# Two decoder layers: every value chunk of the second cross attention by three rounded products, and a new order of key products, first maxima and shifts

**Profile.** How to read it: one execution, slowest core, us unless ns; L and a number is a source line. 1 busy time by engine, 2 the same in 40 slices (tenths; PEclk the granted TensorE clock), 3 DMA queues, 4 the chain that set the end, 5 groups by cost and what they waited for, 6 DMA issues and landing times.

```text
span 197.0 us, 4039 instructions; the slowest of 8 cores (195.3 to 197.0 us)
## 1 busy us (share of the span) xinstructions
PE 183.5 (93%) x1650; PEld 148.1 (75%) x1650; DVE 114.6 (58%) x218; ACT 113.7 (58%) x193; POOL 60.8 (31%) x81
## 2 busy tenths in 40 slices
PE   0897979899999999999999999999999999999994
PEld 0785967678888888887888779778668677668774
DVE  4139777977966646673222344665797894770051
ACT  3136466578778777667699467352222555656632
POOL 7801047995314332242244514322600000000010
PEclk9999999999999999999999999999999999999999
DMA  5999990000000000000000000000000000000000
GB/s 86 286 319 326 254 310 32 7 0 0 2 0 3 0 0 0 3 0 0 0 0 3 2 0 0 3 0 0 2 3 0 0 3 3 3 0 7 0 3 13
DMA packets 3602, 8.25 MB, mean 42 GB/s; under 512 B 800, under 2 KB 1312, under 8 KB 3584
## 3 DMA queue, kind: packets, MB, share of 16 engines
q1 hardware_dynamic: 3440, 7.93, 13.6%
q10 hardware_dynamic: 144, 0.07, 0.1%
HBM read 7.92 MB, written 0.07 MB: 41 GB/s over the span
## 4 chain that ended last, share of the span: by engine, by line
PE 80%; DVE 12%; issue 3%; ACT 2%; POOL 1%; DMA 1%; DVEq 0%; POOLq 0%
PE ps L1223 6%; PE ps L1091 5%; PE ps L690 5%; PE ps L622 5%; PE ps L615 5%; PE ps L683 5%; PE ps L685 5%; PE ps L616 5%; PE ps L684 5%; PE ps L534 3%; PE ps L357 3%; DVE pmax L554 3%; PE ps L1276 3%; PE ps L760 2%; PE ps L1314 2%
## 5 line engine op out<-in xcount | busy, mean ns | idle before, releaser
L663 POOL TENSOR_TENSOR p_lo<-pT,p_hi 125x448 fp32r<-125x448 f32 x20 | 23.8, 1191 | 40.9 <-ACT p_hi L659 40.9
L630 ACT ACTIVATE pT<-ps 125x448 f32<-125x448 f32 x48 | 26.2, 545 | 13.6 <-PE ps L622 12.6
L659 ACT CAST p_hi<-pT 125x448 fp32r<-125x448 f32 x48 | 27.2, 568 | 1.4
L561 DVE TENSOR_REDUCE pmax<-ps 128x1 f32<-128x500 f32 x30 | 19.9, 675 | 11.7 <-PE ps L534 11.6
L663 DVE TENSOR_TENSOR p_lo<-pT,p_hi 125x448 fp32r<-125x448 f32 x28 | 18.4, 659 | 12.3 <-ACT p_hi L659 11.9
L326 POOL TENSOR_TENSOR rstd<-mv,neg_half 128x1 f32<-128x1 f32 x6 | 3.4, 561 | 67.2 <-DVE mv L309 67.2
L652 ACT ACTIVATE pT<-ps 125x2016 f32<-125x2016 f32 x8 | 14.8, 1852 | 12.3 <-PE ps L1223 12.3
L1125 DVE TENSOR_REDUCE pmax<-ps 112x1 f32<-112x500 f32 x30 | 18.5, 672 | 4.7 <-PE ps L1091 4.6
L615 PE MATMUL ps<-q_lo,c_hi 96*125 96x448 f32 x48 | 18.2, 379 | 0.0
L683 PE MATMUL ps<-p_hi,cv_hi 125*97 125x448 f32 x48 | 17.7, 370 | 0.1
L622 PE MATMUL ps<-q_hi,c_hi 97*125 97x448 f32 x48 | 17.7, 369 | 0.0
(11 more groups left out here) (201 smaller groups left out, 364.4 us busy)
## 6 DMA issues: line engine op xcount, KB each, us to landing
ctxa<-in_ctx SPq DMA_DIRECT2D x2, 594.0 KB, 10.0
full<-in_full SPq DMA_DIRECT2D x1, 535.0 KB, 12.8
sa_wq<-in_sa_wq SPq DMA_DIRECT2D x2, 256.0 KB, 4.9
sa_wk<-in_sa_wk SPq DMA_DIRECT2D x1, 512.0 KB, 7.2
sa_wv<-in_sa_wv SPq DMA_DIRECT2D x1, 512.0 KB, 7.9
sa_wo<-in_sa_wo SPq DMA_DIRECT2D x1, 512.0 KB, 9.5
ca_wq<-in_ca_wq SPq DMA_DIRECT2D x1, 512.0 KB, 13.3
ca_wo<-in_ca_wo SPq DMA_DIRECT2D x1, 512.0 KB, 16.9
```

The costliest lines, as they stand in the source:

```text
L630: act.activation(pT[g % DEPTH], ps[0:KP, 2 + g % 3, 0:HS], ACT.Exp, scale=scale).then_inc(sem(n + ".p"), 1)
L659: act.copy(p_hi[g % DEPTH][:, :], pT[g % DEPTH][:, :]).then_inc(sem("ca0.ph"), 1)
L663: eng.tensor_tensor(p_lo[g % DEPTH][:, :], pT[g % DEPTH][:, :], p_hi[g % DEPTH][:, :].bitcast(F32), ALU.subtract).then_inc(sem("ca0" + sig ...
```

**Old kernel.**

- median of 3 runs: 198.22 us (198.22 to 198.44)
- the profiled execution, its time: 198.75 us
- its span on the slowest core (core 1): 197.0 us
- TensorE (PE) busy: 183.5 us, 93%
- VectorE (DVE), ScalarE (ACT), GpSimd (POOL) busy: 58%, 58%, 31%
- granted TensorE clock, mean of each core: 0.999 to 1.0
- self-attention's value products start, query products start: 131.59, 136.86 us
- first pair of maxima, first scores of `cross1_pe` start: 138.17, 151.50 us
- an fp32 value chunk in the loop, from its start to the next pair: 0.63 us (138.59 to 139.22)
- two rounded value chunks in a row, pitch: 0.36 us (123.61 to 123.97)

**Computes.**

```python
# x: 16 x 56 x 128, ctx_768: 16 x 1500 x 96; 16 heads; fp32
x = layer0(x, ctx_768)      # self-attention, cross attention (head size 64), gated MLP
# layer 1, head size 8:
h = layernorm(x, ln1_w, ln1_b)
q, k, v = split(h @ qkv_w + qkv_b)
x = x + softmax(mask(q @ k.T * scale)) @ v @ proj_w + proj_b     # causal and padding mask
h = layernorm(x, ln2_w, ln2_b)
q = h @ q_w + q_b
k = enc @ k_w + k_b                                              # enc = ctx_768
v = enc @ v_w + v_b
x = x + softmax(mask(q @ k.T * scale)) @ v @ out_w + out_b
x = x + gelu(layernorm(x, ln3_w, ln3_b) @ mlp1_w + mlp1_b) @ mlp2_w + mlp2_b
```

**Modification.** All value blocks are made by three rounded products a chunk. Between the transposes of the self-attention's probabilities stand two key products each instead of three, and the self-attention's value products come in two halves, each waiting for its own half of the probabilities, with no key products directly in front. Key block 7 is made while the fourth layer norm runs; block 8 has one product before the first pair of maxima and one behind each of the pairs 0 to 4. Both first shifts come behind the last pair, on TensorE and on VectorE. In the first step of `cross1_pe` one of two groups of idle products is left out. Some banks change hands, and the copies on ScalarE and GpSimd are reordered to match. `values_weights_dve` and `values_weights_pool` are written a second time word for word and `value_product_pe` is added; nothing calls the latter (these are left out below).

```diff
-KEY_BANKS = (3, 6, 4, 2, 5, 5, 5, 2, 6)
+KEY_BANKS = (3, 6, 4, 2, 5, 5, 5, 2, 5)
-VALUE_BANKS = (7, 4, 4, 3, 5, 4)
-ROUNDED_VALUES = (0, 1)
+VALUE_BANKS = (7, 4, 4, 3, 4, 5)
...
                 scores1_step_pe(pe, p)
-                if p == 0:
-                    keep_clock_pe(pe, VALUE_SUMS[0], PAIR_CLOCK)
                 maxima1_slot_pe(pe, slots_at(p)[0])
                 if p == 0:
                     keep_clock_pe(pe, VALUE_SUMS[0], PAIR_CLOCK)
...
                     negated1_dve(dve, 0, slice(0, 2))
-                if k == 2 * NB + 1:
-                    first_shift1_dve(dve, 0, slice(0, 2))
             dve.wait_ge(*upto("ca1.free", maxima(1, 0)))
             negated1_dve(dve, 0, slice(2, 3))
+            first_shift1_dve(dve, 0, slice(0, 2))
             first_shift1_dve(dve, 1, slice(2, 3))
...
                     pe.wait_ge(*upto("ca1.qr", 2))
-                    pe.wait_ge(*upto("keys.f", 9))
                 first_pair1_pe(pe, k)
-                if k == 0:
-                    values_chunk_pe(pe, 2, (3,))
-                elif k < 5:
-                    values_chunk_pe(pe, 3, (k - 1,))
+                if k < 2:
+                    values_chunk_pe(pe, 2, (k + 2,))
+                elif k < 6:
+                    values_chunk_pe(pe, 3, (k - 2,))
                 else:
-                    values_chunk_pe(pe, 4, (k - 5,))
+                    if k == 6:
+                        pe.wait_ge(*upto("vals.done", 3))
+                    values_chunk_pe(pe, 4, (k - 6,))
+                if k < 5:
+                    keys_pe(pe, 8, (k + 1,))
+            values_chunk_pe(pe, 4, (3,))
+            pe.wait_ge(*upto("keys.f", 8))
             first_shift1_pe(pe, 0, slice(0, 2))
+            pe.wait_ge(*upto("keys.f", 9))
+            values_chunk_pe(pe, 5, range(PB))
             pe.wait_ge(*upto("vals.done", 4))
-            values_chunk_pe(pe, 5, range(PB))
             first_shift1_pe(pe, 1, slice(2, 3))
             maxima1_slot_pe(pe, 0)
...
-                if i in ROUNDED_VALUES:
-                    pe.matmul(dst, c_hi[b][0:ONE + 1, keys], v_wr[:, 1, :], start=True, stop=False)
-                    pe.matmul(dst, c_lo[b][:, keys], v_wr[0:C, 0, :], start=False, stop=False)
-                    mm = pe.matmul(dst, c_hi[b][0:ONE + 1, keys], v_wr[:, 0, :], start=False, stop=True)
-                else:
-                    pe.matmul(dst, c_hi[b][0:ONE + 1, keys].bitcast(F32), v_w[:, :], start=True, stop=False)
-                    mm = pe.matmul(dst, c_lo[b][:, keys].bitcast(F32), v_w[0:C, :], start=False, stop=True)
+                pe.matmul(dst, c_hi[b][0:ONE + 1, keys], v_wr[:, 1, :], start=True, stop=False)
+                pe.matmul(dst, c_lo[b][:, keys], v_wr[0:C, 0, :], start=False, stop=False)
+                mm = pe.matmul(dst, c_hi[b][0:ONE + 1, keys], v_wr[:, 0, :], start=False, stop=True)
...
-        def values1_pe(pe):
+        def values1_pe(pe, j):
             pe.wait_ge(*upto("sa1.vb", 2))
             pe.wait_ge(*upto("vals.done", 2))
-            pe.wait_ge(*upto("sa1.p", 2))
-            for m in range(PAIRS):
+            pe.wait_ge(*upto("sa1.p", j + 1))
+            for m in range(4 * j, 4 * j + 4):
...
-            mm.then_inc(sem("sa1.o"), 1)
+            if j == 1:
+                mm.then_inc(sem("sa1.o"), 1)
...
-            keys_pe(pe, 7, (4, 5))
-            pe.wait_ge(*upto("keys.f", 7))
-            residual_pe(pe, "sa1", 5, True)
+            keys_pe(pe, 6, (5,))
+            residual_pe(pe, "sa1", 0, True)
             pe.wait_ge(*upto("sa1.aT", 1))
-            pe.matmul(ps[:, 5, 0:D], aT[:, PAIRS - 1, :], proj_w[:, :], start=False, stop=True).then_inc(sem("sa1.proj"), 1)
+            pe.matmul(ps[:, 0, 0:D], aT[:, PAIRS - 1, :], proj_w[:, :], start=False, stop=True).then_inc(sem("sa1.proj"), 1)
...
-            for i in (5, 6):
-                keys_pool(pool, i)
+            keys_pool(pool, 5)
...
-            for i in (7, 8):
+            for i in (6, 7, 8):
                 keys_pool(pool, i)
...
-            for i in range(6, 9):
+            for i in (6, 7):
                 keys_act(act, i)
             query1_act(act)
             values_act(act, 2)
-            values_act(act, 3)
+            keys_act(act, 8)
             for u in range(1, PARTS):
                 rounded_query1_act(act, u)
-            for i in (4, 5):
+            for i in (3, 4, 5):
                 values_act(act, i)
...
-            ln_dve(dve, "ln4", v(1, "ln2_w"), v(1, "ln2_b"), src=5)
+            ln_dve(dve, "ln4", v(1, "ln2_w"), v(1, "ln2_b"), src=0)
...
             pe.wait_ge(*upto("keys.f", 6))
-            keys_pe(pe, 6, range(3))
+            keys_pe(pe, 6, (0, 1))
             probsT_pe(pe, "sa1", (0,))
-            keys_pe(pe, 6, range(3, 6))
+            keys_pe(pe, 6, (2, 3))
             probsT_pe(pe, "sa1", (1,))
             pe.wait_ge(*upto("sa1.shift", 2))
-            keys_pe(pe, 7, range(3))
-            values1_pe(pe)
-            keys_pe(pe, 7, (3,))
+            values1_pe(pe, 0)
+            values1_pe(pe, 1)
+            keys_pe(pe, 6, (4,))
             project1_pe(pe)
-            keys_pe(pe, 8)
+            keys_pe(pe, 7)
+            ln_pe(pe, "ln4")
             values_chunk_pe(pe, 2, (0,))
-            ln_pe(pe, "ln4")
+            pe.wait_ge(*upto("ln4.hT", 1))
+            query1_pe(pe)
             values_chunk_pe(pe, 2, (1,))
-            pe.wait_ge(*upto("ln4.hT", 1))
-            pe.wait_ge(*upto("keys.f", 9))
-            query1_pe(pe)
-            values_chunk_pe(pe, 2, (2,))
+            pe.wait_ge(*upto("keys.f", 7))
+            keys_pe(pe, 8, (0,))
             first_maxima1_pe(pe)
```

More of the change, by code:

```diff
@@ L1298, in values_weights_pool, with values_weights_dve, value_product_pe @@
                                ).then_inc(sem("vals.w_lo"), 1)
+        def values_weights_dve(dve):
+            dve.wait_ge(*upto("layer1_in", LAYER1))
+            dve.tensor_copy(v_wr[:, 0, :], v_w[:, :]).then_inc(sem("vals.w_hi"), 1)
+        def values_weights_pool(pool):
+            pool.wait_ge(*upto("vals.w_hi", 1))
+            pool.tensor_tensor(v_wr[:, 1, :], v_w[:, :], v_wr[:, 0, :].bitcast(F32), ALU.subtract
+                               ).then_inc(sem("vals.w_lo"), 1)
+        def value_product_pe(pe, i, j, low_):
+            b, k = i // NB, i % NB
+            keys = slice((PB * k + j) * KP, (PB * k + j + 1) * KP)
+            dst = ps[0:KP, VALUE_BANKS[i], j * D:(j + 1) * D]
+            if low_:
+                pe.matmul(dst, c_lo[b][:, keys].bitcast(F32), v_w[0:C, :], start=False, stop=True)
+            else:
+                pe.matmul(dst, c_hi[b][0:ONE + 1, keys].bitcast(F32), v_w[:, :], start=True, stop=False)
         def values_chunk_pe(pe, i, chunks):
```

**Outcome.** Change in run time: +4.9%.

| | before | after |
|---|---|---|
| median, 6 runs each | 198.40 us | 208.33 us |
| ratio, 95% interval | | 1.0491 (1.0467 to 1.0515): slower |
| span of the slowest core in the profiled execution | 197.0 us (core 1) | 206.3 us (core 0) |

The account below looks back on a forecast made before the run. TensorE was taken to bound the stretch from the self-attention's end to the second cross attention, except VectorE in the loop of first maxima. Savings 1.0 + 0.5 + 0.5 = 2.0 us gave 198.2 - 2.0 = 196.2 us, range 195.4 to 197.5.

Parts of the forecast that it names:

- the first step of scores: Second cross attention: without 0.71 us of idle products, next maxima start 0.65 us sooner and second scores follow closely: 0.5 us.
- The first term: Self-attention's end: fewer key products before the transposes, half the value products during ScalarE's second copy: about 1.0 us saved.
- The second: Loop of first maxima: VectorE's read behind pair eight 0.75 us sooner, TensorE's tail some 0.3 us later: 0.5 us left.
- The step that failed: Loop of first maxima: three products save about 0.3 us a chunk on TensorE, VectorE keeps the pace: gain nothing.
- a chain of waits that only moves: Heads, projection, layer norm and query behind the self-attention's value products: all move with the 1.0 us gained there.
- The rival: Behind the first scores: removed idle products and new short waits drop the clock for some microseconds: 199.5 us; slower 0.05.

**Why the prediction was wrong.**

**The main cause.** The changed kernel is 4.9% slower because TensorE's granted clock falls to half, from 2.4 to 1.2 GHz, on nearly all cores, right behind the fourth layer norm or near the end of the loop of first maxima, for up to 31 us. The change made both stretches thinner for TensorE: a value chunk has three records instead of four, and the key products moved. Idle products, whose results nothing reads, restore the clock: with one in front of and one behind the layer norm's transposition, and one behind each of three pairs of maxima, all eight cores kept a mean clock of 0.998 or more in five runs, and the kernel took 197.34 us instead of 208.33, 0.68% less than the kernel before. With only the value chunks of blocks 2 to 5 put back to fp32 the clock also held everywhere (198.07 us). The kernel before with nothing but its value chunks rounded lost the clock on every core and took 205.50 us.

**The sum of the work was right.** The forecast was 1.0 us from the self-attention's value products, 0.5 from the loop's end and 0.5 from the first step of scores. On the one core that kept its clock these measured 0.93, 0.46 and 0.58 us, together 1.97: from the first products of the self-attention to the second step of scores 29.11 us instead of 31.08. The first term came about as it was worked out: against the start of the self-attention its second transposes of probabilities come 0.43 us sooner (5.43 us behind it instead of 5.86) and its value products end 0.91 us sooner (7.43 instead of 8.34). The second came out right partly by luck: from the first read to the end of the last, VectorE is 0.77 us faster, and the tail on TensorE gives back 0.19 and not 0.3, but another 0.12 us goes ahead of the first read (2.42 us from the query products instead of 2.30), which no term had. All this is one core in one execution; with the clock held on all cores by idle products, the kernel as a whole gained 1.34 us (197.34 against 198.68 on the same chip).

**The step that failed** is the one on the value chunks in the loop. It said that three products instead of four records save 0.3 us a chunk on TensorE, that VectorE keeps the pace, and that the outcome is therefore nothing. VectorE does keep the pace (2.20 of 2.2 us busy before and after). But the time saved is then idle time of TensorE: its busy time over two pairs near the loop's end fell from 2.20 to 1.92 us in 2.2, and ahead of the query products from 1.95 to 1.44 in 2.0. That was priced at zero, and the clock made it 12 us. The stretch ahead of the query products was passed over in the same way: the forecast took it for a chain of waits that only moves, and did not ask what key and value products were left in it. The longest wait of TensorE there is 0.36 us, so that no single wait in the profile looks dangerous; with the fp32 chunks back a wait of 0.34 us stands at the same place, and the clock holds.

The 0.3 us itself was mis-sized. It sets two rounded chunks back to back (0.36 us) against the time from an fp32 chunk to the next pair (0.63 us). Like with like, from a chunk to the next pair, a rounded chunk takes 0.47 us (138.12 to 138.59 on core 0 of the kernel before with rounded chunks), so that a pair with its chunk needs 0.89 us of TensorE instead of 1.05; with a key product it is 1.16 instead of 1.28. The saving is thus 0.16 and 0.12 us, and the loss of busy time, 0.28 us in two pairs, agrees. Beside a pace of VectorE of 1.11 us it leaves TensorE 0.22 us of slack a pair instead of 0.06.

**The rival was right in kind and wrong in place.** The prediction named a fall of the clock behind the first scores, through the removed idle products, as the strongest way to the other side, at 199.5 us and with 5% for slower. With these products put back the kernel took 209.60 us. The falls come ahead of the first scores on every core that had one: at 136.3 to 137.6 on three cores and at 144.7 to 146.3 on four, where the core that kept its clock began the scores at 149.93. The price was also too low: "some microseconds" were 10 to 31. On the slowest core the clock was at half for 30.7 us, and its span is 11.5 us longer than that of the core that kept it (206.3 against 194.8).

**Two stretches, each enough.** With idle products around the layer norm alone, the falls behind the query products vanished and those at the loop's end stayed: 203.03 us. With idle products in the loop alone it was the other way round: 211.04 us. The early fall is the costly one, as it takes the whole loop and the first steps of scores with it. In the changed kernel a core that fell early needs 2.04 us for a pair with chunk and key product (137.96 to 140.00 on core 0's TensorE), against 1.16 us on a core that did not. VectorE there, on core 0, at half clock:

```profile
140.90 1.20 DVE L1138 TENSOR_REDUCE pmax<-ps 112x2 f32<-112x1000 f32 x1 [0.84 <-PE ps L1088]
142.93 1.20 DVE L1138 TENSOR_REDUCE pmax<-ps 112x2 f32<-112x1000 f32 x1 [0.83 <-PE ps L1088]
```

VectorE, which had set the pace without a gap, waits 0.83 us for each pair.

**Why the same program differs by core.** In the profiled execution of the changed kernel one core kept its clock and seven lost it, at two places. The metric takes the slowest of eight, so a thin stretch that costs only some cores their clock costs the kernel nearly always. The Trainium skill, "TensorE: Matmul & The Clock Gate", Part 1, says that the monitor behind the gate runs freely and does not start anew with the kernel, so that the place of a change varies from run to run. The scattered places of the falls agree; that this is what separates the cores was not tested here. The same section says that the ratio which this monitor grants is either 4/8 or 8/8, and the trace agrees: the stretches cut at the changes read 0.50 or 1.00.

**What stays open.** The fp32 chunks thicken one chunk in the layer norm and those in the loop together, and were not tried one by one. How much of the thinner layer norm is due to the chunk and how much to the key products that moved is not separated; with the rounded chunks alone in the old order all eight profiled falls came inside the loop, which points to the moved key products for the early ones, but shows no more.

**What to carry to other kernels.**

Where another engine sets the pace, do not price work taken from TensorE at zero: compare TensorE's busy time in that stretch before and after, and if it drops, give a fall of the clock a chance of its own, at the cost of everything that follows until the clock is back. A drop is a warning and no proof: with fp32 chunks in the changed order it was 1.60 us in 2.0 against 1.95 before, and the clock held. After a change, look at each core's granted clock before any wait; a core that kept its clock shows what the change is worth (here 2.0 us), and idle products in the thin stretches win most of it back (197.34 against 198.68 us on the same chip) at 0.4 us of their own. Every thin stretch has to be filled: with the idle products around the layer norm alone the kernel took 203 us, and with those in the loop alone 211.

**What the runs showed of the hardware.**

- In the changed kernel the granted clock fell to half without any wait of TensorE above 0.36 us in the stretches ahead of it, where the profile shows TensorE busy for 1.44 of 2.0 us and for 1.92 of 2.2 us.
- Once down it stayed down for 10 to 31 us in the changed kernel, while the profile showed TensorE fully busy (30.70 of 30.70 us on core 0). At half clock a busy share of 100% says nothing on the work: from the first pair of maxima to the third step of scores that core needs 31.80 us, and the core that kept its clock 19.42.
- Three idle products in the loop cost 0.40 us although VectorE set the pace there; the same three with the layer norm left thin, so that seven of the eight profiled cores ran the loop at half clock, went with a ratio of 1.0594 to the kernel before, against 1.0491 without them.
